# Matmuls on constants into an unused bank, in TensorE's gaps between the last attention step and the expert slots

## The chip, the core and the metric

The kernel runs on one core of a Trainium2 chip, as one launch. The metric is the time of one execution on the device, in microseconds. Before the change it is 304.92 us, the median of 3 runs (304.17 to 304.97). A profile of one further execution is read below: its own time was 304.09 us, and its span, from the first to the last recorded instruction, 302.3 us.

## The reference

The input x is 2 sequences of 1024 tokens with 128 numbers each, all in float32. Two layers follow, each on a layer-normalised input and added to x:

```python
x = x + retention(layernorm(x), Wq, Wk, Wv, Wg, Wo, gn_weight, gn_bias)
x = x + moe(layernorm(x), centroids, ln_g, ln_b, W1, b1, W2, b2)
```

The first layer has 8 heads with queries and keys of 64 (rotated by position) and values of 128. The scores are masked to the past and decayed by a power of a constant of the head, without a softmax; each head's output is normalised, scaled and shifted, multiplied by silu of a gate, and projected back to 128:

```python
o = einsum(scores * decay, v)
o = (o - mean(o)) * rsqrt(var(o) + EPS) * gn_weight + gn_bias
y = einsum(o * silu(g), Wo)
```

The second layer sends each of the 2048 tokens to the one of 8 experts with the largest product of token and centroid. That expert normalises the token again, applies its own scale and shift, and adds a two-layer network 128 to 512 to 128 with a relu between:

```python
assign = argmax(x @ centroids.T)
y = disp + relu(xn @ W1[e] + b1[e]) @ W2[e] + b2[e]
```

## The kernel before

**Retention.** A step n takes 128 tokens of each of the two sequences; there are NC = 8 steps. The kernel carries a state per head from step to step, so a step needs scores only inside its 128 tokens. The steps are software-pipelined by hand: step n also projects the queries, keys, values and gates of step n + 1, and turns, gates and projects the heads' outputs of step n - 1. Steps 2 to 5 are in a loop; the last step (`last_step`, n = 7) is written out apart and has no next step to project.

**After a step's output is there** (`add_residual`, in the last step `add_last_residual`, line 1000), VectorE computes the token's statistics, and GpSimd the reciprocal root. TensorE turns the tokens (`turn_x2`, line 731), ScalarE copies them out of PSUM, TensorE multiplies them with the centred centroids (`logits`, line 737), and ScalarE copies the 8 logits of a token. VectorE finds the largest (`choose`), TensorE counts with a triangle of ones how many earlier tokens went to the same expert (`rank_tokens`, lines 665 and 666), VectorE makes row numbers of it (`place_tokens`, lines 956 and 960), and GpSimd scatters the rows into a table in HBM, `bucket`, by two indirect DMAs (line 352).

**The last step's order on TensorE** is: scores, `turn_z` of step 6 (line 650, 16 transposes of normalised heads), the two halves of `retain` (lines 709 and 714), `project_out` of step 6 (line 695, 16 matmuls), `turn_x2` and `logits` of step 6, `turn_z` of step 7, `rank_tokens` of step 6, four calls of `project_out_pair` for step 7 (line 687, 4 matmuls each), `turn_x2` and `logits` of step 7. Behind it stand `rank_tokens` of step 7 and the experts' totals (line 819). Between `turn_z` and `project_out_pair`, ScalarE scales and shifts the heads (`weigh_heads`, line 484) and a product with the gate is formed: VectorE does pairs 0, 1 and 3 (`gate`, line 923), GpSimd pair 2 (line 334). `project_out_pair(n, 2)` waits for GpSimd's product (`y_done`), the others for VectorE's (`y_dve`).

**Expert slots.** From the totals VectorE plans 23 slots (SLOTS) of up to 128 rows of one expert each, and raises `plan_done`. ScalarE copies the slot's weights to fixed places (`fetch_weights`, lines 570 to 572). SyncE waits for the scattered rows, and then loads the slots' rows from `bucket` (line 297), 8 blocks ahead. For a slot TensorE turns the rows (`turn_rows`, line 828, waiting for the load's semaphore `e_in`), VectorE scales and shifts them (`take_rows`, line 1135), TensorE multiplies with W1 (`first_layer`, line 837), VectorE adds the bias and clips (`hidden`, line 1150), TensorE multiplies with W2 (`second_layer`, line 852), VectorE adds the residual (`finish`, line 1162), and GpSimd scatters the rows to the output (line 439). TensorE's order is `turn_rows` 0 and 1, then for each slot k `first_layer(k)`, `turn_rows(k + 2)`, `second_layer(k - 1)`.

**What sets the order.** Every engine runs its instructions in the order in which they are written; engines meet only at semaphores. PSUM has the banks A to D and four banks U. Bank D is the second of the four banks in which the last step forms its scores; nothing uses it behind those.

Of the kernel before, what the change touches and what calls it, by code (L numbers as in the profile page):

```python
# [16 lines left out]
P = 128  # L17
# [19 lines left out]
def _col(n):  # L37
    global _at
    _at += n
    return slice(_at - n, _at)  # L40
# [9 lines left out]
C_TRI = _col(P)  # L50
# [41 lines left out]
def preln_retention_moe_kernel(nc, x_in, wqkvg_in, wo_in, gn_in, cen_in, lng_in, lnb_in,  # L92
                               w1_in, b1_in, w2_in, b2_in, const_in, out):
    ctx = ExitStack()
    with ctx:
        def sb(name, shape, dt=F32):
            return ctx.enter_context(nc.sbuf_tensor(name, shape, dt))
# [6 lines left out]
        cst = sb("cst", [P, C_ALL])  # L104
# [49 lines left out]
        bankA, bankB, bankC, bankD = [ctx.enter_context(nc.psum_tensor(f"bank{c}", [P, 512], F32)) for c in "ABCD"]  # L154
# [28 lines left out]
        ident = cst[:, C_ID]  # L183
# [401 lines left out]
        def _(pe):  # L585
# [51 lines left out]
            def turn_z(n, logits_read, has_x):  # L637

                pe.wait_ge(z_done, 2 * n + 2)
                if isinstance(n, int) and n == NC - 1:  # L640
                    pe.wait_ge(z_dve, 1)
                for j in range(4):
                    if j == 0 and logits_read is not None:
                        pe.wait_ge(lg_done, logits_read)
                    if j == 1 and has_x:
                        pe.wait_ge(xT_lo_done, n + 3)
                    for h in (2 * j, 2 * j + 1):
                        for b in range(B):
                            c = (h % 2) * 256 + b * P
                            mm = pe.transpose(bankU[j // 2][j % 2][:, c:c + P], z[:, b, h * V:(h + 1) * V], ident)  # L650
                    mm.then_inc(zT_mm, 1)

            def turn_qk(n, odd):
                for i in range(4):
                    pe.wait_ge(rot_add, 4 * n + i + 1)
                    pe.wait_ge(v_low_done if i < 2 else v_high_done, 2 * n + i % 2 + 1)
                    for p in range(HP):
                        mm = pe.transpose(ring[i][:, p * P:(p + 1) * P], rotated_at(odd, i)[:, p * P:(p + 1) * P], ident)
                    mm.then_inc(qkT_mm, 1)

            def rank_tokens(n, bank):

                pe.wait_ge(chosen_done, n + 1)
                o = bank[:, 0:B * E]
                pe.matmul(o, cst[:, C_TRI], chosen.rearrange("p b e -> p (b e)"), start=True, stop=False)
                pe.matmul(o, cst[:, C_ONES], before.rearrange("p b e -> p (b e)"), start=False, stop=True).then_inc(rank_mm, 1)

            def scores(n, b):

                pe.wait_ge(qkT_done, 4 * n + 2 * b + 2)  # L670
                for h in range(H):
                    par, p = h % 2, h // 2
                    q = qkT[par * D:(par + 1) * D, 2 * b, p * P:(p + 1) * P]
                    k = qkT[par * D:(par + 1) * D, 2 * b + 1, p * P:(p + 1) * P]
                    mm = pe.matmul(ring[2 * b + par][:, p * P:(p + 1) * P], k, q, start=True, stop=True)  # L675
                    if h >= H - 2:
                        mm.then_inc(sc_mm, 1)
# [50 lines left out]
            def turn_x2(n, bank):  # L728
                pe.wait_ge(x2_done, n + 1)
                for b in range(B):  # L730
                    mm = pe.transpose(bank[:, b * P:(b + 1) * P], x2[:, b, :], ident)
                mm.then_inc(x2T_mm, 1)

            def logits(n, bank):
                pe.wait_ge(x2T_done, n + 1)
                for b in range(B):
                    mm = pe.matmul(bank[:, 256 + b * E:256 + (b + 1) * E], x2T[:, b, :], centred[:, :], start=True, stop=True)
                mm.then_inc(lg_mm, 1)

            def step(n, odd, prev2, prev, next2):  # L740
# [24 lines left out]
                    x_turn(n + 2)  # L765
                turn_qk(n + 1, 1 - odd)

            def last_step():
                n = NC - 1
                scores(n, 0)  # L770
                scores(n, 1)
                turn_z(n - 1, n - 1, False)
                retain(n, 0, True)
                pe.wait_ge(sc_done, 4 * n + 4)
                rank_tokens(n - 2, bankC)
                retain(n, 1, True)
                pe.wait_ge(sc_done, 4 * n + 1)
                project_out(n - 1)
                pe.wait_ge(sc_done, 4 * n + 3)
                turn_x2(n - 1, bankB)  # L780
                logits(n - 1, bankB)
                turn_z(n, n - 1, False)
                rank_tokens(n - 1, bankA)
                pe.wait_ge(rank_read, n - 1)
                for j in range(4):
                    mm = project_out_pair(n, j)
                mm.then_inc(wo_mm, 1)
                pe.wait_ge(lg_done, n)
                turn_x2(n, bankB)
                logits(n, bankB)  # L790

            pe.wait_ge(id_in, 16)
            x_turn(0)
# [25 lines left out]
                mm = pe.matmul(bankC[:, 0:E], cst[:, C_ONES], a[:, B - 1, :], start=(i == 0), stop=(i == 1))  # L819
            mm.then_inc(totals_mm, 1)  # L820
            pe.wait_ge(rank_read, NC)

            def turn_rows(k):
# [380 lines left out]
```

## Time and profile before

| | before |
|---|---|
| median of 3 runs | 304.92 us (304.17 to 304.97) |
| the profiled execution's own time | 304.09 us |
| its span | 302.3 us |
| TensorE matmuls busy | 267.8 us, 89% |
| VectorE busy | 225.0 us, 74% |
| ScalarE busy | 165.0 us, 55% |
| GpSimd busy | 172.9 us, 57% |
| mean granted TensorE clock | 0.957 |

All positions are in microseconds from the span's start. The last attention step runs from about 208 to 241, the expert slots from 248.7 to the end.
### The profile page before, as it was taken

The page shows a single profiled execution, that of the slowest core. Times are in us where ns is not written, and L with a number is a line of the kernel's source. Part 1 is how long each engine was busy: PE and PEld are TensorE (multiplying, and loading weights), DVE is VectorE, ACT ScalarE, POOL GpSimd, SP SyncE. Part 2 cuts the span into 40 slices and gives each one's busy share as a digit, 9 for nine tenths or more (in the row PEclk, how much of TensorE's full clock was granted, in tenths as well). Part 3 has the DMA queues.
Part 4 walks back from the last instruction along what each step waited for, and adds up shares of the span by engine and source line. Part 5 has one row for each costly group of instructions (what it writes and reads, how often), then busy time and mean ns, then how long its engine had stood idle before and what let it go on. Part 6 is the DMA issues. An engine that isn't in the chain of part 4 may idle for free.

```text
span 302.3 us, 7293 instructions
## 1 busy us (share of the span) xinstructions
PE 267.8 (89%) x2349; PEld 248.2 (82%) x2349; DVE 225.0 (74%) x781; ACT 165.0 (55%) x384; POOL 172.9 (57%) x199
## 2 busy tenths in 40 slices
PE   0799969999999999999999999999869409999990
PEld 0668958998998999889999989999869309999990
DVE  2599935968878696887869687877386727999990
ACT  3942595267449735944773495367364034666640
POOL 3065623953896298369729845972768521555552
PEclk9999998999999999999999999999996857999998
DMA  7999999999810000000000000010000124234300
GB/s 217 352 408 388 416 409 387 384 385 386 278 39 2 0 2 36 2 0 18 18 0 0 36 0 0 4 38 0 2 18 18 37 72 111 87 91 115 106 22 0
DMA packets 19212, 36.90 MB, mean 122 GB/s; under 512 B 2273, under 2 KB 8548, under 8 KB 18800
## 3 DMA queue, kind: packets, MB, share of 16 engines
q1 hardware_dynamic: 17680, 33.33, 31.3%
q0 software_dynamic: 1504, 3.22, 2.9%
q8 instruction: 15, 0.25, 0.3%
q14 instruction: 13, 0.11, 0.1%
HBM read 15.08 MB, written 21.92 MB: 122 GB/s over the span
## 4 chain that ended last, share of the span: by engine, by line
PE 68%; issue 10%; POOL 9%; DVE 4%; ACT 3%; DMA 3%; SPq 1%; POOLq 0%; DVEq 0%
PE bankU L714 10%; PE bankA L695 8%; POOL out L439 7%; PE bankU L650 6%; PE bankU L709 5%; PE bankA L675 3%; PE bankB L675 2%; PE bankB L723 2%; PE bankA L588 2%; PE bankC L588 2%; PE bankA L590 2%; PE bankA L589 2%; PE bankC L723 2%; PE bankC L589 2%; PE bankC L590 2%
## 5 line engine op out<-in xcount | busy, mean ns | idle before, releaser
L334 POOL TENSOR_TENSOR yT<-yT,sg 128x512 f32<-128x512 f32 x29 | 36.7, 1289 | 45.8 <-ACT yT L484 45.8
L467 ACT ACTIVATE z<-bankU,small 128x128 f32<-128x128 f32 x124 | 45.5, 485 | 27.0 <-POOL small L323 27.0
L318 POOL TENSOR_TENSOR small<-small,half_row 128x8 f32<-128x8 f32 (+3 forms) x34 | 41.4, 1218 | 25.5 <-DVE small L915 11.4
L439 POOL DMA_INDIRECT out<-sg,w_raw x23 | 22.3, 970 | 31.1 <-DVE sg L1162 30.8
L484 ACT ACTIVATE yT<-bankU,gn 128x256 f32<-128x256 f32 x64 | 30.0, 574 | 15.9 <-PE bankU L650 15.9
L912 DVE BATCH_NORM_STATS2 st_u<-bankU 128x6 f32<-128x128 f32 x128 | 26.9, 283 | 14.4 <-PE bankU L714 14.4
L714 PE MATMUL bankU<-v_sb,prob 128*128 128x128 f32 x256 | 32.6, 281 | 0.0
L714 PEld LDWEIGHTS bankU<-v_sb,prob 128*128 128x128 f32 x256 | 29.9, 192 | 1.8
L570 ACT ACTIVATE qkT<-w 128x512 f32 x23 | 14.5, 629 | 25.8 <-PE bankU L837 15.2
L1150 DVE TENSOR_SCALAR sg<-bankU,b_cur 128x128 f32<-128x128 f32 x92 | 25.9, 344 | 2.6 <-PE bankU L837 1.8
L328 POOL TENSOR_TENSOR rot_q<-rot_q,rot_sin 128x512 f32<-128x512 f32 x16 | 20.5, 1282 | 11.9 <-DVE rot_sin L906 11.9
L695 PE MATMUL bankA<-wo,yT 128*128 128x128 f32 x224 | 26.2, 275 | 0.0
L695 PEld LDWEIGHTS bankA<-wo,yT 128*128 128x128 f32 x224 | 25.6, 192 | 0.0
L837 PE MATMUL bankU<-sg,qkT 128*128 128x128 f32 x184 | 25.5, 284 | 0.0
L852 PE MATMUL bankU<-v_sb,sg 128*128 128x128 f32 x184 | 24.2, 275 | 0.0
L837 PEld LDWEIGHTS bankU<-sg,qkT 128*128 128x128 f32 x184 | 23.6, 201 | 0.0
L477 ACT ACTIVATE sg<-bankA 128x512 f32<-128x512 f32 (+1 forms) x8 | 4.8, 598 | 34.3 <-PE bankA L590 34.3
L852 PEld LDWEIGHTS bankU<-v_sb,sg 128*128 128x128 f32 x184 | 22.3, 192 | 0.0
L328 POOL TENSOR_TENSOR rot_k<-rot_k,rot_sin 128x512 f32<-128x512 f32 (+1 forms) x16 | 20.6, 1288 | 0.0
L352 POOL DMA_INDIRECT bucket<-rows,to_row x16 | 16.4, 1025 | 6.4 <-issue 3.9
L650 PE MATMUL bankU<-cst,z 128*128 128x128 f32 x128 | 17.4, 294 | 1.4 <-ACT z L467 1.4
L650 PEld LDWEIGHTS bankU<-cst,z 128*128 128x128 f32 x128 | 15.4, 151 | 2.3 <-ACT z L467 1.4
(210 smaller groups left out, 729.5 us busy)
## 6 DMA issues: line engine op xcount, KB each, us to landing
bucket<-fill SPq DMA_DIRECT2D x8, 2112.0 KB, 21.0
w<-in_w SPq DMA_DIRECT2D x2, 2048.0 KB, 21.4
w_raw<-bucket SPq DMA_DIRECT2D x23, 132.0 KB, 2.1
w_raw<-in_wqkvg SPq DMA_DIRECT2D x3, 512.0 KB, 5.0
cst<-in_constants SPq DMA_DIRECT2D x1, 1536.0 KB, 9.5
bucket<-fill SPq DMA_DIRECT2D x1, 924.0 KB, 21.0
x_all<-in_x SPq DMA_DIRECT2D x2, 384.0 KB, 7.8
cst<-in_constants SPq DMA_DIRECT2D x1, 768.0 KB, 6.3
```

Source lines behind the costliest of these rows:

```text
L318: return pool.tensor_tensor(out_ap, in_ap, half_row[:, 0:in_ap.shape[1]], ALU.pow)
L328: pool.tensor_tensor(rotated(n, i), rotated(n, i), rot_sin[:, i % 2, :], ALU.add).then_inc(rot_add, 1)
L334: pool.tensor_tensor(y, y, sg[:, ds(n % 2, 1), 2 * j:2 * j + 2, :].rearrange("p a h n -> p (a h n)"), ALU.mult).then_inc(y_done, 1)
L439: pool.indirect_dma_start(out=out.rearrange("b t d -> (b t) d"), in_=eout[:, k % RING, :], in_offset=None, out_offset=bass.IndirectOffsetO ...
L467: a = act.activation(z[:, b, h * V:(h + 1) * V], bankU[b][h % 2][:, (h // 2) * V:(h // 2 + 1) * V], ACT.Identity, scale=rs_u[:, b, h:h + 1 ...
L484: a = act.activation(yT[:, h, :], bankU[j // 2][j % 2][:, (h % 2) * 256:(h % 2) * 256 + 256], ACT.Identity, scale=gn[:, 0, h:h + 1], bias= ...
L650: mm = pe.transpose(bankU[j // 2][j % 2][:, c:c + P], z[:, b, h * V:(h + 1) * V], ident)
L695: mm = pe.matmul(bankA[:, b * HID:(b + 1) * HID], yT[:, h, b * P:(b + 1) * P], wo[:, h, :], start=(h == 0), stop=(h == H - 1))
L714: mm = pe.matmul(bankU[b][par][:, p * V:(p + 1) * V], prob[:, b, par, p * P:(p + 1) * P], v_sb[:, b, h * V:(h + 1) * V], start=not prev, s ...
L837: mm = pe.matmul(bankU[0][k % 2][:, c * P:(c + 1) * P], w1_cur[:, k % 2, c * P:(c + 1) * P], exT[:, k % 2, :], start=True, stop=True)
L852: mm = pe.matmul(bankU[1][k % 2][:, 0:HID], hidT[:, k % 2, c, :], w2_cur[:, k % RING, c * HID:(c + 1) * HID], start=(c == 0), stop=(c == F ...
L912: ins = eng.bn_stats(st_u[:, b, h, :], bankU[b][h % 2][:, (h // 2) * V:(h // 2 + 1) * V])
```

## The change

A helper `spare_matmuls(count)` is added. It issues `count` matmuls of the constant identity with a constant 128x128 triangle of ones into columns 0 to 127 of bank D. They wait for nothing and raise no semaphore, and nobody reads what they write. It is called at seven places with 2, 2, 5, 2, 2, 7 and 30, 50 matmuls in all. No other engine's instructions change.

```diff
--- before.py
+++ after.py
@@ -765,6 +765,11 @@
                     x_turn(n + 2)
                 turn_qk(n + 1, 1 - odd)
 
+            def spare_matmuls(count):
+
+                for _ in range(count):
+                    pe.matmul(bankD[:, 0:P], ident, cst[:, C_TRI], start=True, stop=True)
+
             def last_step():
                 n = NC - 1
                 scores(n, 0)
@@ -777,8 +782,11 @@
                 pe.wait_ge(sc_done, 4 * n + 1)
                 project_out(n - 1)
                 pe.wait_ge(sc_done, 4 * n + 3)
+                spare_matmuls(2)
                 turn_x2(n - 1, bankB)
+                spare_matmuls(2)
                 logits(n - 1, bankB)
+                spare_matmuls(5)
                 turn_z(n, n - 1, False)
                 rank_tokens(n - 1, bankA)
                 pe.wait_ge(rank_read, n - 1)
@@ -786,8 +794,11 @@
                     mm = project_out_pair(n, j)
                 mm.then_inc(wo_mm, 1)
                 pe.wait_ge(lg_done, n)
+                spare_matmuls(2)
                 turn_x2(n, bankB)
+                spare_matmuls(2)
                 logits(n, bankB)
+                spare_matmuls(7)
 
             pe.wait_ge(id_in, 16)
             x_turn(0)
@@ -819,6 +830,7 @@
                 mm = pe.matmul(bankC[:, 0:E], cst[:, C_ONES], a[:, B - 1, :], start=(i == 0), stop=(i == 1))
             mm.then_inc(totals_mm, 1)
             pe.wait_ge(rank_read, NC)
+            spare_matmuls(30)
 
 
             def turn_rows(k):
```

The first three calls stand on TensorE behind `project_out` of step 6 (L695) and around `turn_x2` (L731) and `logits` (L737); L771 is the added matmul, L650 `turn_z` of step 7.

```order
 L714 MATMUL bankU<-v_sb,prob 128x128 x8
 L695 MATMUL bankA<-wo,yT 128x128 x16
+L771 MATMUL bankD<-cst 128x128 x2
 L731 MATMUL bankB<-cst,x 128x128 x2
+L771 MATMUL bankD<-cst 128x128 x2
 L737 MATMUL bankB<-centred,x2T 128x8 x2
+L771 MATMUL bankD<-cst 128x128 x5
 L650 MATMUL bankU<-cst,z 128x128 x16
 L665 MATMUL bankA<-route,cst 128x16
```

Nothing moved but the rows behind the added ones: `turn_z` now stands behind nine matmuls that were not there.

The next three calls stand behind the last output projection of step 7 (L687), around its `turn_x2` and `logits`, ahead of `rank_tokens` (L665, L666).

```order
 L687 MATMUL bankC<-wo,yT 128x128
 L687 MATMUL bankU<-wo,yT 128x128
+L771 MATMUL bankD<-cst 128x128 x2
 L731 MATMUL bankB<-cst,x 128x128 x2
+L771 MATMUL bankD<-cst 128x128 x2
 L737 MATMUL bankB<-centred,x2T 128x8 x2
+L771 MATMUL bankD<-cst 128x128 x7
 L665 MATMUL bankA<-route,cst 128x16
 L666 MATMUL bankA<-route,cst 128x16
```

Here `rank_tokens` of step 7 stands behind eleven added matmuls, seven of them behind the logits on which it depends.

The last call stands between the totals (line 819 before, 830 after) and the first `turn_rows` (line 828 before, 840 after). First TensorE's order before the change:

```order
L665 MATMUL bankA<-route,cst 128x16
L666 MATMUL bankA<-route,cst 128x16
L819 MATMUL bankC<-route,cst 128x8 x2
L828 MATMUL bankA<-cst,w_raw 128x128
L828 MATMUL bankB<-cst,w_raw 128x128
L837 MATMUL bankU<-sg,qkT 128x128 x4
L828 MATMUL bankA<-cst,w_raw 128x128
```

And the same place after it:

```order
L665 MATMUL bankA<-route,cst 128x16
L666 MATMUL bankA<-route,cst 128x16
L830 MATMUL bankC<-route,cst 128x8 x2
L771 MATMUL bankD<-cst 128x128 x30
L840 MATMUL bankA<-cst,w_raw 128x128
L840 MATMUL bankB<-cst,w_raw 128x128
L849 MATMUL bankU<-sg,qkT 128x128 x4
L840 MATMUL bankA<-cst,w_raw 128x128
```

The 30 are behind TensorE's wait for `rank_read` of step 7, which VectorE raises at its line 956, and ahead of the first turned rows.

## Rows read from the trace of the kernel before

**Rows 1.** page, TensorE's granted clock, 40 equal slices of the span, in tenths.

```profile
PEclk9999998999999999999999999999996857999998
```

**Rows 2.** TensorE by stretch: stretch, its length, busy (instructions), granted clock, DMA share, GB/s.

```profile
41.00:44.00 3.00, 0.86 (x8) 1.00 0.95 390
44.50:47.50 3.00, 2.56 (x24) 0.50 1.05 397
222.00:225.00 3.00, 1.69 (x12) 1.00 0.00 0
225.00:229.00 4.00, 2.88 (x14) 0.53 0.18 68
229.00:232.00 3.00, 3.00 (x16) 0.50 0.00 0
232.00:235.00 3.00, 2.96 (x26) 0.98 0.04 17
235.00:239.00 4.00, 1.08 (x7) 0.99 0.16 57
239.00:241.00 2.00, 1.78 (x8) 0.50 0.00 0
241.00:248.00 7.00, 0.00 (x0) 0.50 0.17 53
248.00:252.00 4.00, 2.71 (x12) 0.50 0.46 120
252.00:256.00 4.00, 3.86 (x32) 0.93 0.41 105
```

**Rows 3.** Timeline, TensorE's gaps: start, length, engine, line, operation, tiles, shape, [idle, releaser].

```profile
223.27 0.41 PE L731 MATMUL bankB<-cst,x 128*128 128x128 f32 x2 [0.60 <-DVE x L993]
224.16 0.61 PE L737 MATMUL bankB<-centred,x2T 128*128 128x8 f32 x4 [0.47 <-ACT x2T L490]
226.12 3.64 PE L650 MATMUL bankU<-cst,z 128*128 128x128 f32 x16 [1.35 <-ACT z L467]
235.62 0.41 PE L731 MATMUL bankB<-cst,x 128*128 128x128 f32 x2 [0.67 <-DVE x L1000]
238.94 0.58 PE L665 MATMUL bankA<-route,cst 128*128 128x16 f32 x2 [1.82 <-DVE route L971]
248.71 0.45 PE L828 MATMUL bankA<-cst,w_raw 128*128 128x128 f32 x1 [7.93 <-DMA w_raw<-bucket]
```

**Rows 4.** Chain of waits, two output projections: start, us, what.

```profile
231.47 0.43 PE bankC L687 x2
233.39 0.22 PE bankU L687 x2
```

**Rows 5.** Timeline, TensorE's work at either clock, columns as in rows 3.

```profile
209.80 1.97 PE L650 MATMUL bankU<-cst,z 128*128 128x128 f32 x16
233.00 0.39 PE L687 MATMUL bankC<-wo,yT 128*128 128x128 f32 x2
250.01 1.92 PE L837 MATMUL bankU<-sg,qkT 128*128 128x128 f32 x8
253.61 1.06 PE L852 MATMUL bankU<-v_sb,sg 128*128 128x128 f32 x8
255.51 1.06 PE L852 MATMUL bankU<-v_sb,sg 128*128 128x128 f32 x8
```

**Rows 6.** Timeline, GpSimd's last gate product.

```profile
230.86 1.26 POOL L334 TENSOR_TENSOR yT<-yT,sg 128x512 f32<-128x512 f32 x1
```

**Rows 7.** Timeline, VectorE: last gate product, last placing, first expert slot.

```profile
232.32 0.68 DVE L923 TENSOR_TENSOR yT<-yT,sg 128x512 f32<-128x512 f32 x1
240.49 0.16 DVE L956 TENSOR_TENSOR route<-bankA,route 128x16 f32<-128x16 f32 x1
252.05 1.12 DVE L1150 TENSOR_SCALAR sg<-bankU,b_cur 128x128 f32<-128x128 f32 x4 [1.06 <-PE bankU L837]
```

**Rows 8.** Chain of waits, the first row block of the slots.

```profile
246.44 2.13 DMA w_raw<-bucket
```

## The prediction

> **What bounds the kernel now.** I read four views: the page's row of TensorE's granted clock, that row again by stretch, the timeline of TensorE where the clock is low, and the chain of waits through that part. TensorE has 89% of the span, and the clock is full except in a few slices past the middle of the last attention step [rows 1]. By stretch [rows 2] the reader sees where: 1.00 until 225, 0.53 and 0.50 from 225 to 232, 0.98 and 0.99 until 239, 0.50 from there to 252, and 0.93 in the four microseconds behind. So some 20 us run at 1.2 GHz, and in them fall TensorE's work between `turn_z` and the output projection, and the first two expert slots. The timeline [rows 3] shows what stands ahead of each fall: the engine waiting, for 0.60, 0.47 and 1.35 us in turn before the first, and for 0.67 and 1.82 us and once more shortly around the second; the gap of 7.93 us before the first expert rows comes when the clock is low already.
>
> **The cost of a spare matmul.** The nearest row is an output projection of the same shape and type, 128x128 float32: 0.43 us at half clock and 0.22 us at full clock [rows 4]. The groups of 2, 2, 5, 2, 2, 7 and 30 are then 0.44, 0.44, 1.1, 0.44, 0.44, 1.55 and 6.7 us at full clock, and 0.86, 0.86, 2.15, 0.86, 0.86, 3.0 and 12.9 at half. The gaps that cover them are 0.60, 0.47, 1.35, 0.67, about 0.47 again, 1.82 and 7.93 [rows 3]. At full clock each group fits its gap, so it delays nothing; at half clock none does. That decides the case. The first groups do meet the full clock: it is 1.00 from 222 to 225 [rows 2].
>
> **What a held clock gives in the attention tail.** Here TensorE is not alone. `turn_z` takes 3.64 us at half clock [rows 3]; the same 16 transposes took 1.97 at full [rows 5]. But ScalarE, VectorE and GpSimd stand between it and the projection, and GpSimd's gate product for pair 2 ends at 230.86 + 1.26 = 232.12 [rows 6], at the end of a chain of GpSimd's own that doesn't wait for `turn_z`. Before, the eight matmuls of pairs 2 and 3 began at 233.00 [rows 5], because the eight of pairs 0 and 1, half of them at 0.43 or more, were still running. At full clock these two pairs take 8 x 0.22 = 1.8 us and are done before GpSimd is, so pair 2 can start at about 232.2. Pair 3 needs VectorE's product, which even at its old time of 232.32 + 0.68 = 233.00 [rows 7] is there when pair 2 ends, 232.2 + 0.9 = 233.1. What is late next is thus GpSimd, and the gain is 233.00 - 232.2 = 0.8 us. It passes on whole: residual, statistics, reciprocal root, scaling, placing and scatter follow one another, and the first rows arrive 0.8 earlier. Between there and the scatter a faster TensorE gains nothing, since VectorE's placing at 240.49 [rows 7] comes right behind its own scaling. Bounds: if the clock falls again under `turn_z` and stays low, `turn_z` ends near 229 (half its length at either clock), pairs 0 and 1 take 8 x 0.43 = 3.4 until 232.4, and pairs 2 and 3 as long again until 235.8, instead of 233.00 + 8 x 0.22 = 234.8: a loss of 1.0. If GpSimd too gets done earlier, pair 1 is next (ScalarE's and VectorE's work for it ends no more than half a microsecond sooner), a gain of 1.3. I take 0.8, the one that rests on a row.
>
> **What it gives in the slots.** The first rows land at 246.44 + 2.13 = 248.57 [rows 8], the second a microsecond later, and `first_layer(0)` starts at 250.01; its eight records take 1.92 us [rows 5], against 1.06 for eight of a later slot, which start 0.9 apart. `second_layer(0)` starts at 253.61. From there a slot takes 255.51 - 253.61 = 1.90 us [rows 5], set by TensorE. With the clock full from the start: `first_layer(0)` ends at 250.9, VectorE's `hidden(0)` begins 0.3 later as it did before and takes 1.12 [rows 7], until 252.3, and `second_layer(0)` starts at 252.4. `first_layer(1)` and two turns fit between. Gain 253.61 - 252.4 = 1.2 us, kept to the end, as the slots behind run at TensorE's pace. Bounds: at best 0.2 more, if the handoffs shrink too. At worst the slots meet a new low stretch of their own. The two low stretches that ended by work lasted over 3 us (about 44 to 48) and nearly 7 (225 to 232) [rows 2]; 7 us low would cost the slots 3.5 us of TensorE work, where before they lost 1.2, so a loss of 2.3.
>
> **The 30.** They start when VectorE has read the ranks, at 240.49 + 0.16 = 240.65 [rows 7], or 239.85 with the 0.8. At full clock they end at 246.5; the first rows land at 247.8. They leave 1.3 us idle, then a transpose, another microsecond, a transpose, and `first_layer(0)` at 249.2. The work ahead (2, 2 and 7 spares around logits and ranks) fills most of 234 to 239, so I expect the clock to be full when they begin. If it is not, each spare at half clock takes 0.21 more, and six of them (1.3 us) end before the rows land.
>
> **Sum.** 304.09 - 0.8 - 1.2 = 302.1 us for an execution like the profiled one. That one lies 0.8 below the median of the runs shown. Since both terms depend on where the clock happens to rise, I read the spread of those runs as partly that, and a held clock takes it away; so I leave the 302.1 as it is.
>
> The rows of `turn_z` show one thing that speaks against: from 225 to 229 TensorE is busy 2.88 of 4.00 us [rows 2], nearly all of it with these transposes, and the clock stays at half; it comes back only during the projections. The Trainium skill, "TensorE: Matmul & The Clock Gate", Part 4, says that the full clock "doesn't engage" for transposes. By that rule `turn_z` of step 7 is, for the clock, like a gap, and the nine spares ahead of it don't carry the clock over; by the trace alone it might be only slow to rise. The trace agrees as far as it goes. This makes the second rival.
>
> **The rivals.**
> 1. The clock falls once more in the thin stretch between the spares' end and `first_layer(0)`, 2.7 us with two transposes in them. For it: a stretch of 41 to 44 with 0.86 us busy, and that with transposes, was followed by 0.50 [rows 2]; the first fall came after gaps that were shorter still. Against: the 30 stand right ahead, denser than anything there. Then the slots start low as before and the second term is gone: 304.09 - 0.8 = 303.3.
> 2. The clock falls during `turn_z` and is low for the projections. Against: pairs 0 and 1 would still be done near GpSimd's product, so only pairs 2 and 3 count, and only if the clock does not rise before them, as it did before at 232. Price as bounded above: 304.09 + 1.0 - 1.2 = 303.9.
> 3. Slower: the constants hold neither clock nor raise it, so that the change doesn't do what it says, and the 30 run at half clock ahead of `turn_rows(0)`, which is queued behind them. 239.85 + 30 x 0.43 = 252.75, when the first rows have been there for 5 us. Both rows are then in, so `first_layer(0)` follows after a turn and VectorE's part, 1.0 us, at 253.75 and not 249.2: 304.09 - 0.8 + 4.55 = 307.8. It decides from about the eighth spare at half clock on (the spares' end at 248.2, one microsecond ahead of 249.2), and four more, 0.8 us, eat up the gain of the attention tail. For it: 0.50 from 239 on [rows 2]. Against: the projections, matmuls of just this form, ran on from half clock to full at 232 [rows 2, 4].
>
> **How the numbers follow.** The forecast has 0.56, the first rival 0.27, the second 0.08, the third 0.09. The likeliest gives 302.1, on its own 301.0 to 302.8 (1.3 and 1.2 + 0.2 in place of 0.8 and 1.2 downward with some room, a few half-clock matmuls upward). To leave out no more than 2 in 10 the range has to hold the first two rivals, 303.3 and 303.9, with some tenths more: 301.0 to 304.2. A measurement of this kernel tells 0.3% (0.9 us) from no change; against the median of 304.92 that bound is 304.0. Faster: all of the forecast and half of the first rival, 0.70. Same: the rest of it and most of the second, 0.21. Slower: 0.09.
>
> **What would show it.** The granted clock 1.00 through 225 to 232 and 239 to 252; `turn_z` of step 7 at about 2 us; pair 2 right behind GpSimd's product, with GpSimd at its old time; the 30 spares in 6.7 us, ended before the first rows' DMA; `first_layer(0)` at 1.06 us for its eight records and `second_layer(0)` 2.4 us behind its start and not 3.6. I am wrong where spares of 0.43 stand right ahead of `turn_rows(0)`, where the clock falls between 246 and 250, or where GpSimd's product moves.

## The result and the profile after

The changed kernel takes 303.32 us, the median of 20 runs (302.22 to 305.12); the kernel before took 304.80 in 20 runs beside them (304.17 to 306.14). The ratio is 0.996, with a 95% interval of 0.9941 to 0.9979. In a second set of 12 runs the ratio was 0.999 (0.9971 to 1.001). The 20 runs lie in two groups, 11 at 302.2 to 303.4 and 9 at 304.3 to 305.1, so their median stands at the edge of the lower one, and in the second set only 2 of 12 are in the lower. So the first set shows a gain of 0.4%, the second none that can be told from noise, and the forecast of 302.1 us, 0.9% below the median, named a gain more than twice as large as came.

The profiled execution of the changed kernel took 305.12 us, the longest of the 20, with a span of 302.7 us. On its page the row of TensorE's busy time and that of the granted clock answer to the 267.8 us of before and to [rows 1]:

```profile
PE 277.4 (92%) x2449; PEld 257.2 (85%) x2449; DVE 225.1 (74%) x781; ACT 165.0 (55%) x384; POOL 173.2 (57%) x199
...
PEclk9999997999999999999999999999999997999997
```

The clock's dip between the last attention step and the slots is gone, up to one slice. By stretch, in the columns of [rows 2]:

```profile
225.00:229.00 4.00, 3.80 (x33) 1.00 0.18 68
229.00:232.00 3.00, 2.47 (x19) 1.00 0.00 0
239.00:241.00 2.00, 1.08 (x9) 1.00 0.00 0
241.00:248.00 7.00, 6.96 (x60) 1.00 0.12 40
248.00:252.00 4.00, 2.10 (x12) 0.84 0.52 133
252.00:256.00 4.00, 4.00 (x29) 0.73 0.39 104
```

The reader sees 1.00 from 225 to 248, where before 0.50 to 0.53 stood in four of these stretches, and then a new fall: 0.84 and 0.73 from 248 to 256, in the first expert slots. The timeline of TensorE in this execution (start, length, engine, line, operation, tiles, shape, [idle, releaser]; L771 are the spare matmuls, L840 and L849 are the lines that were L828 and L837 before):

```profile
227.00 1.94 PE L650 MATMUL bankU<-cst,z 128*128 128x128 f32 x16 [0.20 <-issue]
...
233.24 0.49 PE L687 MATMUL bankC<-wo,yT 128*128 128x128 f32 x2 [1.43 <-POOL yT L334]
...
241.04 6.96 PE L771 MATMUL bankD<-cst 128*128 128x128 f32 x60 [0.81 <-DVE route L968]
249.10 0.33 PE L840 MATMUL bankA<-cst,w_raw 128*128 128x128 f32 x1 [1.09 <-DMA w_raw<-bucket]
250.24 0.33 PE L840 MATMUL bankB<-cst,w_raw 128*128 128x128 f32 x1 [0.81 <-DMA w_raw<-bucket]
250.40 1.63 PE L849 MATMUL bankU<-sg,qkT 128*128 128x128 f32 x8
...
252.03 1.91 PE L849 MATMUL bankU<-sg,qkT 128*128 128x128 f32 x8
...
253.95 1.15 PE L864 MATMUL bankU<-v_sb,sg 128*128 128x128 f32 x8
```

`turn_z` takes 1.94 in place of 3.64 [rows 3], the 30 spares take 6.96 and end a microsecond before the first rows are there; `first_layer(0)` starts at full clock and is caught by the fall on its way, 1.63, and the eight records behind it take 1.91.

One execution cannot be set against another by its end, since they differ ahead of the change. So every profile below is read by five stages, each from the start of one instruction to the start of the next: the span's start; VectorE's residual of step 6 (L993 before); its last residual (L1000); `first_layer(0)`; `second_layer(0)`; the span's end.

| execution | to residual 6 | to last residual | to first_layer(0) | to second_layer(0) | to the end | residual 6 to the end |
|---|---|---|---|---|---|---|
| before, as shown | 222.71 | 12.29 | 15.02 | 3.60 | 48.68 | 79.58 |
| before, b1 | 222.34 | 11.75 | 15.10 | 3.52 | 48.68 | 79.05 |
| before, b2 | 224.13 | 11.75 | 15.13 | 3.84 | 49.10 | 79.83 |
| before, b3 | 222.94 | 12.31 | 15.15 | 3.31 | 48.75 | 79.52 |
| changed, as shown | 223.58 | 11.75 | 15.07 | 3.55 | 48.76 | 79.13 |
| changed, e10 | 224.56 | 11.75 | 15.13 | 2.53 | 48.74 | 78.15 |
| changed, a1 | 223.38 | 11.75 | 15.02 | 3.65 | 48.67 | 79.09 |
| changed, a2 | 222.43 | 11.74 | 15.05 | 2.46 | 48.75 | 78.00 |
| changed, a3 | 222.94 | 11.75 | 15.14 | 2.52 | 48.78 | 78.20 |

From step 6's residual on, the mean is 79.50 in the four profiles before and 78.51 in the five after: 0.98 us, or 0.3% of 304.8, which lies between what the two sets of runs gave. The first stage, whose code is the same in all of them, differs by over 2 us from one execution to the next.

### The profile page after: what moved, and what is told of

Same layout as the page of the kernel before. It is cut to its first block, busy times and chain, and to the rows that moved or that the text cites. A ratio compares the mean times of both kernels' runs of the same rounds, so it can differ in the third digit from the quotient of the medians.

```text
span 302.7 us, 7490 instructions
## 1 busy us (share of the span) xinstructions
PE 277.4 (92%) x2449; PEld 257.2 (85%) x2449; DVE 225.1 (74%) x781; ACT 165.0 (55%) x384; POOL 173.2 (57%) x199
## 3 DMA queue, kind: packets, MB, share of 16 engines
HBM read 15.08 MB, written 21.92 MB: 122 GB/s over the span
## 4 chain that ended last, share of the span: by engine, by line
PE 65%; POOL 12%; issue 10%; DVE 4%; DMA 3%; ACT 3%; SPq 1%; POOLq 0%; DVEq 0%
PE bankU L714 10%; POOL out L439 7%; PE bankA L695 7%; PE bankU L709 5%; PE bankU L650 4%; PE bankA L675 3%; PE bankB L675 2%; POOL small L318 2%; PE bankB L723 2%; PE bankA L588 2%; PE bankC L588 2%; PE bankC L589 2%; PE bankA L590 2%; PE bankA L589 2%; PE bankC L590 2%
## 5 line engine op out<-in xcount | busy, mean ns | idle before, releaser
L334 POOL TENSOR_TENSOR yT<-yT,sg 128x512 f32<-128x512 f32 x29 | 36.6, 1286 | 46.1 <-ACT yT L484 46.1
L924 DVE BATCH_NORM_STATS2 st_u<-bankU 128x6 f32<-128x128 f32 x128 | 26.9, 282 | 14.5 <-PE bankU L714 14.5
L570 ACT ACTIVATE qkT<-w 128x512 f32 x23 | 14.5, 629 | 25.9 <-PE bankU L849 15.6
L695 PE MATMUL bankA<-wo,yT 128*128 128x128 f32 x224 | 26.2, 275 | 0.0
L849 PE MATMUL bankU<-sg,qkT 128*128 128x128 f32 x184 | 25.7, 286 | 0.0
L695 PEld LDWEIGHTS bankA<-wo,yT 128*128 128x128 f32 x224 | 25.6, 192 | 0.0
L849 PEld LDWEIGHTS bankU<-sg,qkT 128*128 128x128 f32 x184 | 23.7, 201 | 0.0
L709 PE MATMUL bankU<-state,qkT 64*128 64x128 f32 x224 | 16.3, 284 | 0.8 <-issue 0.8
L650 PE MATMUL bankU<-cst,z 128*128 128x128 f32 x128 | 15.9, 277 | 0.2 <-issue 0.2
```

What stands on the lines that cost most here:

```text
L334: pool.tensor_tensor(y, y, sg[:, ds(n % 2, 1), 2 * j:2 * j + 2, :].rearrange("p a h n -> p (a h n)"), ALU.mult).then_inc(y_done, 1)
L695: mm = pe.matmul(bankA[:, b * HID:(b + 1) * HID], yT[:, h, b * P:(b + 1) * P], wo[:, h, :], start=(h == 0), stop=(h == H - 1))
L709: pe.matmul(bankU[b][par][:, p * V:(p + 1) * V], qkT[hs, 2 * b, p * P:(p + 1) * P], state[hs, b, p * V:(p + 1) * V], start=p == 0, stop=Fa ...
L849: mm = pe.matmul(bankU[0][k % 2][:, c * P:(c + 1) * P], w1_cur[:, k % 2, c * P:(c + 1) * P], exT[:, k % 2, :], start=True, stop=True)
```

## The experiments

Ratios are to runs of the kernel before on the same chip, made together with the experiment's. An edit is to the changed kernel where nothing else is said.

**One part alone: the 20 without the 30.** The last call is left out.

```diff
             pe.wait_ge(rank_read, NC)
-            spare_matmuls(30)
```

> The six small groups (2, 2, 5, 2, 2, 7) without the 30. Theory: the attention tail's gain is 0.5 us and no more, because GpSimd's gate product moved with it (231.92 after, 230.86 before); the clock falls in the long gap ahead of the first rows in every run, so the slots start low as before: about 304.3, ratio 0.998, and no run near 302.4. Rival A: the tail gains nothing that lasts, all of the change's gain is the 30's: 304.8. Rival B: the tail is worth the whole 0.8 to 1.0: 303.9.

Measured: 304.55 us (12 runs) beside 304.91 before (29 runs), ratio 0.9997 (0.9978 to 1.0016). The stages of its profile are 223.42, 11.75, 15.19, 3.76, 48.66. TensorE ahead of the slots and `first_layer(0)`:

```profile
249.05 0.45 PE L839 MATMUL bankA<-cst,w_raw 128*128 128x128 f32 x1 [8.98 <-DMA w_raw<-bucket]
...
250.35 1.92 PE L848 MATMUL bankU<-sg,qkT 128*128 128x128 f32 x8
```

The last residual comes after 11.75 us, as in every execution with the 20, and the slots start low after a gap of 8.98 us. By its ratio the time is that of before, as rival A has it, but the interval reaches down to the theory's 0.998: these runs can't tell a gain of 0.5 us from none. Rival B, the whole 0.8 to 1.0, falls. The profiles of before further down show that the gain to look for was smaller still.

**The other part alone: the 30 without the 20.** The six other calls are left out.

```diff
-                spare_matmuls(2)
...
-                spare_matmuls(7)
...
             spare_matmuls(30)
```

> The 30 without the six small groups. Theory: the clock is low when the 30 begin, as it was at 241 before; the stream itself brings it up after some us at 0.43 each, so that the 30 end later, close to the first rows or just behind them, and the thin stretch in front of the slots is gone: the slots start at full clock in most runs, about 303.6, with few runs in a slower group. Rival (the third of the prediction): products of constants do not raise the clock; 30 x 0.43 = 12.9 us stand ahead of the first rows: above 308.

Measured: 303.98 us (12 runs) beside the same runs of before, ratio 0.9969 (0.9952 to 0.9987). Stages 223.12, 11.56, 16.36, 2.53, 48.74. The stretch of the 30:

```profile
239.00:246.00 7.00, 6.26 (x32) 0.54 0.11 41
```

And TensorE's timeline there:

```profile
240.39 9.81 PE L771 MATMUL bankD<-cst 128*128 128x128 f32 x60 [0.74 <-DVE route L962]
...
251.03 1.13 PE L843 MATMUL bankU<-sg,qkT 128*128 128x128 f32 x8 [0.61 <-DVE sg L1141]
```

The 30 begin at half clock and take 9.81 us in place of 6.96; they end with the first rows long there, and the stage to `first_layer(0)` is 16.36, 1.3 more than before. The slots then run at full clock, 2.53 to `second_layer(0)`. The rival falls: the clock rose while TensorE did nothing but products of constants. By the ratio the 30 alone give about as much as the whole change. The tail of this profile, 11.56, is shorter than any with the 20 in which GpSimd still forms the product: its `turn_z` was slow (3.30), but the clock was back for the projections, and pair 2 waited 0.52 for GpSimd's product, which ended 9.41 behind step 6's residual, as before the change.

**The thin stretch filled.** 35 spares in place of 30, and 4 more between the first two row transposes.

```diff
-            spare_matmuls(30)
+            spare_matmuls(35)
...
             turn_rows(0)
+            spare_matmuls(4)
             turn_rows(1)
```

> All of the change, with 35 in place of 30 and 4 more spares between the transposes of the first and the second row block, so that no stretch ahead of the slots is thin. Theory: the slower group of the changed kernel's runs (304.3 to 305.1, 9 of 20) is the fall of the clock in that stretch; it disappears, and all runs lie at 302.0 to 303.5, median 302.5. Rival: the two groups come from something ahead of the change (the profiled run was already 0.87 late at the last step's residual): two groups 2 us apart remain, median as with the change, about 303.3.

Measured: 304.24 us (12 runs) beside the same 304.91, ratio 0.9973 (0.9945 to 1.0002): the theory missed by 1.7 us. The profile, one of 303.38 us, is what it asked for, with stages 223.61, 11.75, 15.01, 2.46, 48.74, 77.96 from step 6's residual on:

```profile
241.08 8.08 PE L771 MATMUL bankD<-cst 128*128 128x128 f32 x70 [0.82 <-DVE route L969]
...
250.37 1.06 PE L849 MATMUL bankU<-sg,qkT 128*128 128x128 f32 x8
...
252.83 1.13 PE L864 MATMUL bankU<-v_sb,sg 128*128 128x128 f32 x8
```

The runs' mean granted clock was 0.986 or more in all 12, so no run had more than some 8.5 us at half clock in its span (twice 0.014 of 302), and yet they spread over 2.8 us. So the slots' clock is not all that makes runs differ. It was run again, on a second chip:

> The bridge once more (35 spares, and 4 between the first two row transposes), since its 12 runs spread over 302.9 to 305.7 while the granted clock was 0.986 or more in every one. Theory: the clock is held through the slots in every run, and the spread comes from ahead of the change (where in the first 60 us the clock rises and falls) or from disturbances of that chip: now 302.3 to 303.6, median below 303.3. Rival: more spares cost something of their own; again half of the runs above 304.2.

Measured: 303.49 us (12 runs, 302.28 to 305.18) beside 304.47 before (35 runs), ratio 0.9964 (0.9939 to 0.9989). Here the profile shows what the longer block costs. By stretch:

```profile
41.00:48.00 7.00, 4.34 (x52) 1.00 1.01 387
239.50:245.00 5.50, 5.44 (x34) 0.69 0.13 49
```

And in TensorE's timeline:

```profile
239.56 9.71 PE L771 MATMUL bankD<-cst 128*128 128x128 f32 x70 [0.81 <-DVE route L969]
...
252.68 1.13 PE L864 MATMUL bankU<-v_sb,sg 128*128 128x128 f32 x8 [0.28 <-DVE sg L1163]
```

In this execution the clock did not fall at 41 to 48, as it did in the kernel before [rows 2], and the first stage is the shortest of all, 222.09; but it fell under the 35, they take 9.71, and the stage to `first_layer(0)` grows to 16.38. So in both profiles the slots run at full clock (2.46 to `second_layer(0)`), and more spares have a price of their own whenever they meet the low clock. Both the theory and its rival were half right.

**GpSimd taken out of the tail.** All of the change, and the last step's gate product of pair 2 moved to VectorE, with the products of pairs 2 and 3 ahead of its scaling. The last residual also gets a wait: it overwrites rows that GpSimd must have read (`rs_done`).

```diff
 # GpSimd, last_step
-                gate(n, 2)
 # VectorE, last_step
                 gate(n, 1)
+                gate(n, 2)
                 place_tokens(n - 1, bankA, True)
-                scale_rows(n - 1, True)
-                gate(n, 3)
+                gate(n, 3)
+                scale_rows(n - 1, True)
 # TensorE, project_out_pair
-                if j == 2:
-                    pe.wait_ge(y_done, 4 * n + 1)
-                else:
-                    pe.wait_ge(y_dve, min(j, 2) + 1)
+                pe.wait_ge(y_dve, j + 1)
 # VectorE, add_last_residual
+                eng.wait_ge(rs_done, n)
```

> All of the change, and the last step's gate product of pair 2 moved from GpSimd to VectorE, with VectorE's products of pairs 2 and 3 ahead of its scaling. Theory: with the clock held GpSimd's product sets the attention tail; without it pair 2 starts about 1.5 us earlier and the last residual 1 us or more: two groups as with the change, each 1.0 to 1.5 us lower, median about 302. Rival: VectorE takes GpSimd's place, since its scaling and GpSimd's scatter behind it move later: no difference to the change, 303.3.

Measured: 302.46 us (6 runs, 302.03 to 303.32) beside 304.91 before, ratio 0.9927 (0.9903 to 0.995). Stages 224.34, 10.19, 15.40, 2.46, 49.04. It ran again on another chip:

> The change with the gate product of pair 2 on VectorE once more, on another chip and with more runs. Theory: last residual at 10.2 in place of 11.75, kept to the end in every run: 1.5 us below the changed kernel, about 0.6% below before (0.994), median 302.6 to 303.0. Rival: its first 6 runs were lucky in the first stage; no more than 0.3% below before.

Measured: 302.59 us (6 runs, 302.20 to 302.89) beside 304.87 before (11 runs), ratio 0.9918 (0.9896 to 0.9939). Stages 224.23, 10.19, 15.39, 2.52, 48.75. VectorE's timeline in this profile (L931 is the gate product, L1027 the scaling; the first row holds pairs 1 and 2):

```profile
230.56 1.33 DVE L931 TENSOR_TENSOR yT<-yT,sg 128x512 f32<-128x512 f32 x2
...
232.11 1.06 DVE L931 TENSOR_TENSOR yT<-yT,sg 128x512 f32<-128x512 f32 x1
233.09 0.47 DVE L1027 TENSOR_SCALAR rows<-z,small 128x128 f32<-128x128 f32 x2
```

All four products are done by 233.2, 5.5 us behind the start of `turn_z` at 227.65, and the last residual comes 1.56 us earlier than in the changed kernel. The stage behind it gives 0.3 back. By its ratio, on either chip, this is the fastest kernel of the study; from step 6's residual to the end its two profiles take 77.1 and 76.9, against 78.0 to 79.1 in the changed kernel. Its rival falls. The moved product and the new order on VectorE were not tested apart; in the changed kernel it was GpSimd's product that pair 2 waited for (1.43).

**The same without any spare.** The gate product moved, on the kernel before.

> The kernel before with the gate product of pair 2 on VectorE and no spare matmul at all. Theory: where the clock is low TensorE's own 16 projections set the tail, so the moved product gains less than with the spares: last residual 0.3 to 1 us earlier than before on average, slots low as before: 304.0. Rival: the tail is GpSimd's in every run, the spares do nothing there, and the gates alone give what they gave on top of the change, 1.5 us: 303.2.

Measured: 304.82 us (12 runs) beside 304.79 (17 runs), ratio 0.9996 (0.9976 to 1.0017). In its profile, of an execution with a low clock from 225 to 232, the last residual comes after 12.32 us, as in the profile of before. TensorE's first projection there, and the row of the third row block:

```profile
230.37 0.77 PE L683 MATMUL bankC<-wo,yT 128*128 128x128 f32 x2
...
252.75 0.47 PE L824 MATMUL bankA<-cst,w_raw 128*128 128x128 f32 x1 [0.73 <-DMA w_raw<-bucket]
```

The projections start at 230.37 and run one behind the other, the first four at half clock: in this execution TensorE is the bound, and GpSimd's product didn't matter. (The second row is a late load of this execution, which adds 0.73 to its slots.) The rival falls: the moved product takes 1.5 us off the tail with the spares, and without them its runs show no gain, to within some 0.2%. What it does in an execution where the clock holds by itself, no profile shows.

**Both together.** The bridge's 39 spares and the moved gate product.

> The bridge and the gate product of pair 2 on VectorE together. Theory: both causes are independent: the clock is held in every run and the tail is 1 us shorter than with the change: median 302.0, all runs at 301.5 to 303. Rival: one of the two takes the other's gain, median 302.5 as with the gates alone.

Measured: 303.29 us (12 runs) beside 304.47 before, ratio 0.9952 (0.993 to 0.9974). Stages 223.97, 10.18, 16.61, 2.45, 48.75. The tail is as short as above, and the 35 spares, at half clock for a part again, take 1.2 us back in this profile. The theory missed. In runs the 39 are not clearly worse or better than the 30: 0.9952 here against 0.9927 and 0.9918, with intervals that touch, but 0.9964 against 0.999 without the moved product, on one chip.

**Transposes in place of matmuls.**

```diff
-            spare_matmuls(30)
+            for _ in range(60):
+                pe.transpose(bankD[:, 0:P], cst[:, C_TRI], ident)
```

> The change with 60 transposes of constants in place of the 30 matmuls: as many passes of 128 columns, 6.6 us at full clock. Theory: transposes do not hold the clock (under turn_z alone it stayed at half before): it falls while they run, they take 0.21 to 0.23 each from there and end up to several us behind the first rows: 306 or more. Rival: they hold it as matmuls do: 303.3 with two groups, as with the change.

Measured: 304.25 us (12 runs), ratio 1.0002 (0.9982 to 1.0022), beside 0.999 for the changed kernel in the same runs. The theory missed. The rival's two groups at 303.3 did not come either, but its mechanism did in the profile, that of the 302.36 us execution, the shortest of the 12. By stretch:

```profile
239.50:247.00 7.50, 6.77 (x60) 1.00 0.13 43
247.00:252.00 5.00, 3.00 (x23) 1.00 0.44 124
```

And the 60 in TensorE's timeline:

```profile
239.82 6.77 PE L834 MATMUL bankD<-cst 128*128 128x128 f32 x60 [0.81 <-DVE route L969]
```

The clock stayed at 1.00 through 6.8 us of nothing but transposes, and stayed there in the slots, 2.46 to `second_layer(0)`.

**The changed kernel again** (e10 in the table), for its profile and beside the bridge.

> The changed kernel itself, for a second profile and for runs beside the bridge on the same chip. Theory: two groups again, one with a mean clock near 0.987 at 302.2 to 303.4 and one near 0.981 at 304.3 to 305.1; in the profile the slots start at 1.00 in the first and fall to 0.50 in the second. Rival: no groups, the clock of the slots has nothing to do with the time.

Measured: 304.30 us (12 runs, 302.35 to 304.88) beside 304.47 before, ratio 0.999 (0.9971 to 1.001). The profile is one of 304.52 us, and its slots don't fall to 0.50, as the theory had it. By stretch:

```profile
241.00:248.00 7.00, 6.19 (x41) 0.76 0.11 39
248.00:252.00 4.00, 3.56 (x31) 1.00 0.37 101
```

And in TensorE's timeline:

```profile
242.02 8.59 PE L771 MATMUL bankD<-cst 128*128 128x128 f32 x60 [0.81 <-DVE route L968]
250.45 0.27 PE L840 MATMUL bankA<-cst,w_raw 128*128 128x128 f32 x1
251.16 0.33 PE L840 MATMUL bankB<-cst,w_raw 128*128 128x128 f32 x1 [0.44 <-DMA w_raw<-bucket]
```

Here the clock fell under the 30, which take 8.59 and are still running when the first rows land. That costs next to nothing: the second rows are what `first_layer(0)` waits for (0.44), the stage is 15.13 against 15.02, and the slots are at full clock, 2.53. The execution is late by its first stage, 224.56, and a mean clock of 0.979 doesn't tell where the low stretches were.

**Three more profiles of the kernel before.**

> The kernel before, for a second profile of it, read by stages: start to the residual of step 6 (222.71 before), from there to the last residual (12.29), to first_layer(0) (15.02), to second_layer(0) (3.60). Theory: the first stage varies by some 2 us from run to run (222.1 to 224.6 in the kernels so far, whose code there is the same), and so do the second and the fourth, with where the clock falls and rises: 11.6 to 13.5 and 2.5 to 4.5. Rival: the profile of before was typical, all four within 0.3.

> The kernel before, for a third profile. Theory: the first stage again between 222.1 and 224.6, the second between 11.6 and 13.5, the fourth between 2.5 and 4.5, each by where the clock falls and rises. Rival: all within 0.3 of 222.71, 12.29 and 3.60.

> The kernel before, for a fourth profile. Theory: the first stage again between 222.1 and 224.6, the second between 11.6 and 13.5, the fourth between 2.5 and 4.5, each by where the clock falls and rises. Rival: all within 0.3 of 222.71, 12.29 and 3.60.

Measured: executions of 303.32, 305.85 and 304.58 us; their stages are in the table above. The first stage spreads over 1.8 us, as expected, and the rival falls. The second is 11.75 in two of four, without a single spare. TensorE in b1 by stretch:

```profile
225.00:229.00 4.00, 2.90 (x25) 1.00 0.18 68
229.00:232.00 3.00, 1.57 (x13) 1.00 0.00 0
232.00:235.00 3.00, 2.33 (x18) 1.00 0.12 45
```

And in the timeline its `turn_z` and its first projection of pair 2:

```profile
225.76 1.94 PE L650 MATMUL bankU<-cst,z 128*128 128x128 f32 x16 [1.35 <-ACT z L467]
...
232.00 0.49 PE L687 MATMUL bankC<-wo,yT 128*128 128x128 f32 x2 [1.43 <-POOL yT L334]
```

In this execution the clock held through 225 to 235 by itself, `turn_z` takes 1.94 as in the changed kernel, and pair 2 waits 1.43 for GpSimd, as there. In b2 `turn_z` takes 2.80, at half clock for a part only, and the tail was GpSimd's too. The fourth stage is 3.3 to 3.8 in all four: the slots always start low.

**Three more profiles of the changed kernel.**

> The changed kernel, for a third profile by stages. Theory: the stage from step 6's residual to the last residual is 11.75 in every run, set by GpSimd; from there to the end either 66.2 to 66.4 (clock held, or fallen under the 30 and back), or 67.4 (fallen in the slots). The first stage lies anywhere in 222.1 to 224.6. Rival: the last stage is the same in all runs, and only the first stage tells fast runs from slow ones.

> The changed kernel, for a fourth profile by stages. Theory: 11.75 to the last residual; from there to the end 66.2 to 66.4 or 67.4 by where the clock falls; the first stage anywhere in 222.1 to 224.6. Rival: only the first stage tells fast runs from slow ones.

> The changed kernel, for a fifth profile by stages. Theory: 11.75 to the last residual; from there to the end 66.2 to 66.4 or 67.4 by where the clock falls; the first stage anywhere in 222.1 to 224.6. Rival: only the first stage tells fast runs from slow ones.

Measured: executions of 304.70, 302.23 and 302.95 us, stages in the table. The theory holds: 11.75 in each, and behind the last residual 67.3 (a1, the clock falls in the slots), 66.3 (a2, held) and 66.4 (a3, fallen under the 30, which take 8.59). a2 by stretch:

```profile
241.00:248.00 7.00, 5.87 (x54) 1.00 0.19 60
248.00:252.00 4.00, 3.17 (x23) 1.00 0.49 132
```

And in the timeline `first_layer(0)` and `second_layer(0)`:

```profile
249.22 1.06 PE L849 MATMUL bankU<-sg,qkT 128*128 128x128 f32 x8
...
251.68 1.13 PE L864 MATMUL bankU<-v_sb,sg 128*128 128x128 f32 x8
```

That is the execution that the prediction describes: 1.00 throughout, `first_layer(0)` at 1.06, `second_layer(0)` 2.46 behind its start. It is also the one nearest to its time, 302.23 us, with some luck: behind step 6's residual it takes 78.00 and not the 77.58 that the two terms would leave of 79.58, and its first stage is short, 222.43.

## Why the prediction was right or wrong

The direction was right, and so was the mechanism where it was met; the size was not. By its steps:

- **A spare costs 0.22 us and each group fits its gap at full clock**: right. The 30 took 6.96, and no spare delayed another instruction where the clock was full.
- **The attention tail, 0.8 us**: too large. Step 6's residual to the last one is 12.29 in the profile that I read and 11.75 after, 0.54. The part that failed is that GpSimd's product would stay at its old time, as the end of a chain of its own. It moved, by 0.2 measured from step 6's residual: the product ended 9.41 behind it before and 9.60 after. Where it stayed at 9.41 and the projections were fast, in the profile of the 30 alone, the tail is 11.56, 0.73 below 12.29 and so nearly the 0.8. Rows of GpSimd and VectorE tell how it moves, at the end of this list. A two-column product of GpSimd takes 0.20 where VectorE rests, and 0.73 where VectorE's product of 128x512, with both inputs in SBUF, begins at the same moment. With `turn_z` faster, VectorE's product comes earlier and falls on GpSimd's short operations, and the chain to `gate(n, 2)` grows. The Trainium skill, "SBUF — State Buffer", "Who interferes with whom", says that a VectorE instruction with two SBUF inputs contends with a GpSimd instruction that reads SBUF; the two rows that start at 228.79 and 228.80, of which the short one ends only when the long one does, agree.
- **The same term, in the mean**: less than that. In two of the four profiles of before the tail was 11.75 already; their mean is 12.03, so the 20 spares give 0.28. So little is inside the noise of the runs of the 20 alone. The profile that I read was one with a longer tail, and I took it for the rule.
- **The slots, 1.2 us**: right where the clock held, 3.60 to 2.46. It held in three of the five profiles of the changed kernel (once throughout, twice after a fall under the 30). In the other two the first rival came, a fall in the thin stretch ahead of the slots, and the stage is 3.55 and 3.65. I gave it 0.27. The mean of the five is 2.94, a gain of 0.66 against the profile of before.
- **The 30**: the price of a low start was right in kind. In two profiles they took 8.59 and were late for the first rows, and it cost about 0.1, as the second rows came later still. The third rival, a stream that does not raise the clock, is refuted: it rose under the 30 in every profile in which it was low when they ran.
- **The second rival**: it didn't come. The 60 transposes kept the clock at 1.00, and in b1 `turn_z` ran at full clock without any spare ahead of it. That the full clock "doesn't engage" for transposes, as "TensorE: Matmul & The Clock Gate" in the Trainium skill has it (Part 4), is not what these runs show. What remains of it is [rows 2]: at half clock, four microseconds that were mostly transposes did not bring it up.
- **The sum**: the step that failed most. The two terms give 2.0 us, but 302.1 is 2.8 below the median: the other 0.8 is the lead of the one execution that I started from. I took its 304.09 as it was, with the argument that the spread of the runs came from the tail and the slots and that a held clock would take it away. Most of it comes from ahead of the change: the first stage lies at 222.1 to 224.6 in all 18 profiles of the study, 223.27 in the mean (223.03 in the four of before), and the profile that I read had 222.71. That alone is up to 0.56 us. The changed kernel's runs spread no less than those of before: 2.9 us against 2.0. What makes the first stage differ is in good part the clock again, in the low stretch behind 44 (0.50 in [rows 2], the 8 in the seventh slice of [rows 1]), where the change puts nothing. I used it as a measure of a low stretch, and left it out as a cost that differs between runs; rows on it stand at the end.

The rows on GpSimd's chain, first in the timeline of before (POOL is GpSimd, DVE is VectorE):

```profile
227.93 0.20 POOL L362 TENSOR_TENSOR small<-small 128x2 f32<-128x2 f32 x1
...
228.36 0.69 DVE L923 TENSOR_TENSOR yT<-yT,sg 128x512 f32<-128x512 f32 x1 [1.03 <-ACT yT L484]
```

And in that of the changed kernel, as shown:

```profile
228.79 0.69 DVE L935 TENSOR_TENSOR yT<-yT,sg 128x512 f32<-128x512 f32 x1 [0.58 <-ACT yT L484]
228.80 0.73 POOL L362 TENSOR_TENSOR small<-small 128x2 f32<-128x2 f32 x1
...
231.28 1.99 DVE L1030 TENSOR_SCALAR rows<-z,small 128x128 f32<-128x128 f32 x2 [0.40 <-POOL small L318]
...
231.92 1.26 POOL L334 TENSOR_TENSOR yT<-yT,sg 128x512 f32<-128x512 f32 x1
```

Before, the short operation was over when VectorE's product began; after, the two begin together. VectorE's scaling (L1030) and GpSimd's own product of pair 2 (L334) overlap in both; the scaling takes 1.99 here and 1.44 before. All 18 profiles agree on the short operation: where `turn_z` took 3.30 or more (before as shown, b3, the 30 alone, the moved product without spares), VectorE's product began 5.65 behind step 6's residual or a little later, and the operation took 0.20; in the other 14, spares or none, it began at 5.2 and the operation took 0.72 to 0.74.

The rows on the first stage, TensorE from 43 to 52 in the bridge's second profile, in the one of before that I read and in e10, in the columns of [rows 2]:

```profile
43.00:52.00 9.00, 7.59 (x69) 1.00 1.04 385
43.00:52.00 9.00, 8.30 (x67) 0.81 1.03 383
43.00:52.00 9.00, 8.15 (x59) 0.62 1.04 385
```

The granted clock of these nine microseconds is 1.00 in two of the 18 profiles (the bridge's second and a3), 0.81 in 13 and 0.62 in three (b2, e10, the first with GpSimd out of the tail). From the turned queries at about 40 (L658) to the next `retain` (L709) TensorE gets on in 11.6 us, 12.8 to 13.2 and 14.5. What stands ahead of that ends at 39.6 to 41.5, and what follows up to step 6's residual takes 169.8 or 169.9 in all 18. So the low clock there goes with 1.2 us or more in most profiles and up to 2.9, where the two terms of the forecast were to win 2.0. Spares in that place were not tried.

Put together: of the 2.0 us of gain, 0.26 were lost in the tail's size and 0.54 in the slots by executions in which the clock fell again, and 0.06 each in the stage around the 30 (15.08 in the mean against 15.02) and in the last one (48.74 against 48.68), which leaves 1.07 against the profile that I read and 0.98 against the four. The first stage puts the base 0.56 higher. Together that is 1.5 us, where the two sets of runs lay 1.2 (303.32) and 2.2 (304.30) above the forecast. Open is what sets the fall of the clock from one execution to the next, how often each of the three cases comes (five profiles are too few to tell), and what made the bridge's runs spread over 2.8 us on the first chip, as only one of them was profiled; the range of the first stage, 2.5, would cover most of it.

## What to carry to other kernels

Spare matmuls in gaps can hold TensorE's clock, but what they are worth is what the next engine leaves: here GpSimd's product took over after 0.5 us, and only with it moved as well did the kernel get 0.7 to 0.8% faster, where the spares alone gave 0.1 to 0.4% and the moved product alone nothing that the runs show. Fill a gap to just short of the data that ends it, as a longer block becomes a delay itself when it meets the low clock. Before a sum is made against one profile, ask which of its stages vary from run to run: two or three profiles of the same kernel, read by stages, would have shown that this one had a short first stage and a long tail, and that the clock falls at 44 us too.

## What the runs showed of the hardware

- Where the clock falls differs between executions of one kernel. In the kernel before it held through the whole tail once (b1) and fell there three times; in the changed kernel it fell in the slots twice, under the 30 twice, and not at all between 50 and 290 us once. From 43 to 52 us it was low for a part in 16 of 18 profiles.
- Short GpSimd operations of 128x2 took 0.20 us alone and 0.73 us beside a VectorE product of two SBUF operands, and GpSimd's reciprocal root of the same size 1.14 or 1.26 in place of 0.74. VectorE's scaling of two 128x128 tiles took 1.99 us next to GpSimd's products in the changed kernel and 0.47 with the last of these moved away.
- 60 float32 transposes back to back took 6.77 us and 30 float32 matmuls 6.96, at a granted clock of 1.00 under both.
